# Three casting FFN weight loads moved to other places of the GpSimd queue

**Profiler page.** One profiled execution on the slowest core, in us unless ns is written; L12 is line 12 of the kernel. 1 busy time (PEld: TensorE's weight loads), 2 busy tenths in 40 slices (PEclk: granted clock), 3 DMA queues, 4 the chain that ended last, 5 costly groups with the idle time before them and its releaser, 6 DMA issues.

```text
span 196.4 us, 3057 instructions; the slowest of 8 cores (190.6 to 196.4 us)
## 1 busy us (share of the span) xinstructions
PE 179.1 (91%) x1172; PEld 150.7 (77%) x1172; DVE 130.9 (67%) x224; ACT 110.9 (56%) x194; POOL 55.4 (28%) x65
## 2 busy tenths in 40 slices
PE   7889999999999999999999985999999997887870
PEld 7568889788889888999999974999899774343330
DVE  1268776749682967735746606439999378999864
ACT  5275735462484458535575505277399779777530
POOL 2000150430030431310025000114042046878490
PEclk9999999999999999999999998799999999999999
DMA  6989789785210300447755999999700000020025
GB/s 128 258 330 330 205 279 288 264 256 168 72 58 3 107 0 0 157 167 254 214 134 121 154 204 201 259 206 170 229 2 5 0 0 0 2 81 29 0 107 213
DMA packets 12590, 27.76 MB, mean 141 GB/s; under 512 B 1696, under 2 KB 4768, under 8 KB 12576
## 3 DMA queue, kind: packets, MB, share of 16 engines
q1 hardware_dynamic: 9968, 24.43, 39.1%
q0 software_dynamic: 2608, 3.15, 11.8%
HBM read 28.62 MB, written 2.10 MB: 156 GB/s over the span
## 4 chain that ended last, share of the span: by engine, by line
PE 53%; SPq 13%; DMA 12%; DVE 12%; ACT 5%; issue 2%; POOL 1%; DVEq 0%; ACTq 0%
PE kg L656 9%; PE kg L650 9%; PE kg L653 9%; DMA ctxT_raw<-in_s_wup_dram 7%; SPq L339 5%; DMA ctx_raw<-in_ctx_dram 5%; PE double L798 4%; PE single L715 3%; DVE sm L990 3%; SPq L336 2%; DVE kT_room L998 2%; PE double L756 2%; PE single L682 2%; PE double L662 2%; PE double L694 2%
## 5 line engine op out<-in xcount | busy, mean ns | idle before, releaser
L650 PE MATMUL kg<-kT_parts,w_parts 128*128 128x256 f32 x128 | 37.5, 293 | 0.0
L656 PE MATMUL kg<-kT_parts,w_parts 128*128 128x256 f32 x128 | 36.5, 285 | 0.0
L653 PE MATMUL kg<-kT_parts,w_parts 128*128 128x256 f32 x128 | 36.4, 285 | 0.0
L852 DVE TENSOR_TENSOR w_parts<-w_raw,w_parts 128x1024 fp32r<-128x1024 f32 x22 | 26.8, 1220 | 10.1 <-ACT w_parts L488 10.0
L650 PE MATMUL kg<-ctxT_parts,w_parts 128*128 128x512 f32 x64 | 26.7, 417 | 1.3 <-ACT w_parts L466 1.3
L488 ACT ACTIVATE w_parts<-w_raw 128x1024 fp32r<-128x1024 f32 x22 | 23.2, 1054 | 4.7 <-PE kg L656 3.9
L653 PE MATMUL kg<-ctxT_parts,w_parts 128*128 128x512 f32 x64 | 25.2, 394 | 0.2 <-DVE ctxT_parts L858 0.2
L656 PE MATMUL kg<-ctxT_parts,w_parts 128*128 128x512 f32 x64 | 25.2, 394 | 0.0
L650 PEld LDWEIGHTS kg<-kT_parts,w_parts 128*128 128x128 f32 x128 | 24.9, 195 | 0.3
L653 PEld LDWEIGHTS kg<-kT_parts,w_parts 128*128 128x128 f32 x128 | 24.8, 194 | 0.3
L656 PEld LDWEIGHTS kg<-kT_parts,w_parts 128*128 128x128 f32 x128 | 24.7, 193 | 0.0
(11 more groups left out here) (195 smaller groups left out, 375.8 us busy)
## 6 DMA issues: line engine op xcount, KB each, us to landing
w_raw<-in_w_chunks_dram SPq DMA_DIRECT2D x22, 512.0 KB, 6.6
ctxT_raw<-in_ctx_T_dram SPq DMA_DIRECT2D x8, 256.0 KB, 9.3
xs<-in_x_dram SPq DMA_DIRECT2D x4, 512.0 KB, 11.9
ctx_raw<-in_ctx_dram SPq DMA_DIRECT2D x4, 512.0 KB, 8.3
out_dram<-xs SPq DMA_DIRECT2D x8, 256.0 KB, 2.1
w_raw<-in_w_chunks_dram SPq DMA_DIRECT2D x4, 256.0 KB, 7.7
wuT<-in_w_up_T_dram POOLq DMA_DIRECT2D x1, 1024.0 KB, 19.6
wdT<-in_w_down_T_dram POOLq DMA_DIRECT2D x1, 1024.0 KB, 29.0
```

Of the source, the lines that this page charges most:

```text
L650: nc.tensor.matmul(bank, w_hi[:, i % 2, k, :], of_hi, start=(k == 0), stop=False)
L653: nc.tensor.matmul(bank, w_hi[:, i % 2, k, :], of_lo, start=False, stop=False)
L656: ins = nc.tensor.matmul(bank, w_lo[:, i % 2, k, :], of_hi, start=False, stop=(k == KD - 1))
L852: nc.vector.tensor_tensor(w_lo[:, i % 2, :, :].rearrange("p k m -> p (k m)"), w_raw[:, i % RAW, :], w_hi[:, i % 2, :, :].rearrange("p k m ...
```

**Timings so far.**

| what | value |
|---|---|
| time, median of 3 runs | 200.16 us (199.96 to 200.25) |
| the profiled execution's own time | 198.42 us |
| span of the profiled core (core 1, the slowest) | 196.4 us, mean granted clock 0.991 |
| span of core 3 | 190.6 us, mean granted clock 0.997 |
| busy share of the span: TensorE, VectorE, ScalarE, GpSimd | 91%, 67%, 56%, 28% |
| casting queue: MB written, share of the 16 DMA engines | 3.15 MB, 11.8% |
| SyncE's DMA queue: MB, share of the 16 DMA engines | 24.43 MB, 39.1% |

**Task.**

```python
x = x + tanh(g_xattn[0]) * softmax_attention(layernorm(x), ctx)            # key = value = ctx
x = x + tanh(g_ffn[0]) * lora_experts(layernorm(x), A, B, Wr, br)          # 8 experts of rank 16, soft routing
x = x + tanh(g_xattn[1]) * projected_attention(layernorm(x), ctx, Wq, bq, Wk, bk)
x = x + tanh(g_ffn[1]) * quant_ffn(layernorm(x), w_gate, w_up, w_down, ...)

def quant_ffn(x):                       # D = 1024, I = 512
    qg, sg = dynamic_quant(x.bf16, inv_gate); qu, su = dynamic_quant(x.bf16, inv_up)
    inter = silu((qg @ w_gate.T) * sg * s_wgate) * ((qu @ w_up.T) * su * s_wup)
    qi, si = dynamic_quant(clip(inter, -10, 10).bf16, inv_inter)
    return (qi @ w_down.T) * si * s_wdown
```

**Patch.**

`load_ffn.0` (`w_up`) moves ahead of the last context split, `load_ffn.2` (`w_down`) directly behind it, and `load_ffn.1` (`w_gate`) behind `var3.2`; `var2.3` now comes after all three. The loads themselves, and what they wait for, stay as they are.

```diff
     "gpsimd": """
-var1.0 ctx.0 var1.1 var2.0 var1.2 ctx.1 var2.1 var1.3 ctx.2 var3.0-1 var2.2 ctx.3 var3.2 var2.3 load_ffn.0 load_ffn.2
-load_ffn.1 var3.3 var4.0 codes.0 var4.1 codes.1 gate.0 var4.2 silu.0 codes.2 var4.3 gate.1 codes.3 down.0 gate.2
+var1.0 ctx.0 var1.1 var2.0 var1.2 ctx.1 var2.1 var1.3 ctx.2 var3.0-1 var2.2 load_ffn.0 ctx.3 load_ffn.2 var3.2
+load_ffn.1 var2.3 var3.3 var4.0 codes.0 var4.1 codes.1 gate.0 var4.2 silu.0 codes.2 var4.3 gate.1 codes.3 down.0 gate.2
 silu.1-2 gate.3 silu.3 down.1-2
```

**Estimate beforehand.** TensorE was taken to bound the stage, with one gap on the slowest core. Minus 5.8 us for gap and clock, plus 1.5 us for contention, made about minus 4: 196.2 us, range 193.0 to 200.0 us.

**Effect.** Change in run time: +3.9%.

The changed kernel is slower: 207.0 to 208.2 us beside 200.2 us, a ratio of 1.0388 with a 95% interval of 1.0333 to 1.0443. Medians and ratios leave out executions in which several cores had a clearly lower clock than in the kernel's other executions or, where a ratio is given, a time over 1.5% above its fastest. The profiled execution took 208.2 us; its slowest core is core 5, with a span of 206.2 us. Core 5 of the kernel before had 194.7 us.

The account below looks back on a forecast made before the run.

Parts of the forecast that it names:

- What bounds the stage, and the gap: Query-key weight chunks: TensorE bounds, almost gapless; on the slowest core VectorE stands 5.7 us, TensorE 3.2 us behind it.
- How the gap was to go: By 105 us one cast in flight instead of three, which removes most of TensorE's 3.2 us behind the up-scale row.
- The size of the gain: TensorE's gap and the clock loss after it, core 1 (196.4 us) against core 3 (190.6 us): at most 5.8 us.
- GpSimd's own steps: Issuing the casts costs GpSimd 1.4 us or less each and falls into time in which it waits.
- The charge for contention: Weight chunk loads: with two casts in flight some chunks come 1 to 2 us late; 1.5 us charged in all.
- The rival named beforehand: Chunk loads at 79 to 106 us take 9.5 to 12.8 us; TensorE stalls 6 us; about 201 us; slower 0.16.
- The clock: Core 1's clock loss after TensorE's gap (granted clock 0.991) goes with the gap; both together at most 5.8 us.

**Why the prediction was wrong.**

The measured outcome is a slowdown of 3.9% in one comparison and 2.6% in another. Its main cause: two of the three casting loads were moved into the 78 to 104 us in which a weight chunk is due every 2.7 to 4.4 us, and there they slowed the chunk loads of core 5, the slowest after the change, from a median of 4.7 us to 12.6 us, so that TensorE waited for chunks. With only those two loads moved, the spans of cores 4 to 7 grew by 5.9 us; with the same places but four fifths of those loads' bytes left at the old place, by 0.6 us.

- **What bounds the stage, and the gap.** Forecast: TensorE bounds it, with one gap on core 1, the slowest before the change (3.2 us), since VectorE stands 5.7 us for a scale row that lands behind three casts. This held for the kernel before. Issuing only that row earlier, casts untouched, took the wait away and left TensorE busy 35.95 of the 36 us from 104 to 140 us.
- **How the gap was to go.** Forecast: with fewer casts in flight the row lands in time. This did not happen. The row stands behind late chunk loads in SyncE's list, so on core 5 it was issued at 114.15 us instead of 104.70 us and landed in 12.2 us instead of 12.4 us. VectorE's wait for it went because VectorE itself came to it 13.7 us later, 3.2 us of which were there before the first moved load and the rest behind late chunks.
- **The size of the gain.** Forecast: at most 5.8 us, read from the spans of core 1 and core 3. It was too large: with the row early cores 4 to 7 gained 2.4 us and the device time 2.8 us. The comparison of two cores took in 1.3 us of head start that have nothing to do with the gap (core 3 issued the same chunk load at 76.78 us, core 1 at 78.10 us), and core 1 had the widest gap: TensorE's wait was 3.2 us there, 2.0 us on cores 5 and 7.
- **GpSimd's own steps.** Forecast: the issues of 1.4 us or less fall into its waiting time. This held: the context split behind the first moved load still waited 2.30 us for ScalarE.
- **The charge for contention: the step that failed.** Forecast: some chunks 1 to 2 us late, 1.5 us in all. Measured on core 5: chunk loads of 12.6 us in the median and up to 16.6 us, against about 8 us of room, and TensorE idle for 8.3 us in the 62 us from 78 us on, where the same core had been idle for 2.0 us. From ScalarE's split of chunk 9 to that of chunk 23 it took 8.3 us longer. The charge left out that lateness is handed on, which stood only in the rival below: with three buffers a late chunk delays the issue of the third one behind it, and the chain of waits that reaches TensorE runs through the loads of chunks 13 and 16, 10.99 and 16.62 us.
- **What the trace of before had said.** The casting queue took 11.8% of the 16 DMA engines over 196.4 us, so 7.7 us of all engines for each cast; a chunk took about 1.65 us (39.1% of 196.4 us for 24.43 MB, times 0.524 MB). Before the change the stretch of 78 to 104 us had a DMA share of 0.65 on core 5, so 9.1 of its 26 us were free. Two casts want 15.4 us: an estimate that doesn't fit, by 6.3 us. After the change the share of core 5 lay between 0.93 and 1.13 in every slice of 4 or 5 us from 86 to 130 us. A full stretch is not enough for a loss, though. From 104 to 140 us the share was 0.96 before the change, and chunk loads took 8.1 to 11.4 us on core 5, yet TensorE waited for none of them. The chunks had more room there: ScalarE's splits of chunks 18 to 21 came 16.4 to 22.3 us behind those of the third chunk ahead, those of chunks 13 to 17 only 10.2 to 11.5 us. That the room makes the difference is argued, not shown alone.
- **The rival named beforehand** was this very case: all chunk loads there take 9.5 to 12.8 us, lateness adds up over three buffers to 6 us of TensorE stall, and the time is 201 us. Its mechanism happened, and its stall was about right (idle time grew by 6.3 us on core 5). Its price was too low (measured: 203.3 to 208.2 us), as 200.2 us plus 6 us comes to 201 us only if nearly the whole gain of 5.8 us is set against it.
- **The clock.** The forecast counted on getting back the clock that follows TensorE's gap; instead wider gaps cost more of it. On core 5 TensorE was busy 3.1 of the 8 us from 102 to 110 us, and the granted clock averaged 0.66 in the 5 us behind, so it was in part at the lower of its two levels (2.4 and 1.2 GHz); before, TensorE was busy 3.0 of the 5 us from 115 to 120 us, with 0.73 in the 5 us behind. From 104 to 140 us the mean was 0.91, against 0.95 before, about 1.4 us by estimate.

The Trainium skill, page "DMA: Bandwidth & Descriptors", section "Issuing engines are not separate DMA queues", says that DMAs started by different engines run on the same 16 DMA engines and interleave. The trace agrees: on core 5 the median of the chunk loads, which SyncE issues, went from 4.7 to 12.6 us when GpSimd's casts ran beside them. The same page's section "Rules for kernel authors" advises, to overlap DMA with compute, to issue a DMA early and wait for it late, so that its fixed setup cost overlaps. Here issuing two loads earlier cost 2.6 to 3.9%: the measurement decides, and in these runs the early issue was harmful where a stream with little room shared the DMA engines.

**What to carry to other kernels.**

Before a large load is moved, set its engine time (the queue's share of the 16 engines times the span, divided by its loads) against the free DMA share of the stretch that it moves into, and not only its issue time against the engine's waits. If it doesn't fit, ask which loads will be late and when they are due. Here landing times of some 10 us cost TensorE nothing from 104 to 140 us, while from 78 to 104 us, where chunks were due every 2.7 to 4.4 us, a median of 12.6 us grew into a stall, since with three buffers a late load delays the issue of a later one. When a small load is late behind large ones, move the small one: the quarter-megabyte row alone, issued some 9 us earlier, won 2.4 to 2.8 us where moving the large ones lost 6.

**What the runs showed of the hardware.**

By the time that its packets took, a load that casts float32 to bfloat16 costs about what its reading costs: 7.7 us of all 16 engines for 2.10 MB read and 1.05 MB written, which is 3.7 us for each MB read and 7.3 us for each MB written, where the plain loads of the same trace took 3.1 us for each MB (76.8 us for 24.43 MB). Both figures are averages over the whole trace, contention included. Whether the packets are held by the DMA engines themselves or by the memory behind them no run separates. The bandwidth on the profile's page counts the bytes written (27.76 MB in 196.4 us is its mean of 141 GB/s, with 3.15 MB for the three casts), so a stretch full of casts looks slow: in the changed kernel core 5 had a DMA share of 1.04 at 158 GB/s from 85 to 90 us; before, core 1 had 0.79 at 292 GB/s from 90 to 95 us, with plain loads alone. The DMA share, not the GB/s, tells whether there is room.
